# Ten tables looked up by matmul instead of eleven, a ring of marks, and three gather buffers in a recommendation tower

**Trace summary.** One profiled execution on the slowest core, in us unless ns is written; L12 is line 12 of the kernel. 1 busy time (PEld: TensorE's weight loads), 2 busy tenths in 40 slices (PEclk: granted clock), 3 DMA queues, 4 the chain that ended last, 5 costly groups with the idle time before them and its releaser, 6 DMA issues.

```text
span 434.8 us, 14369 instructions
## 1 busy us (share of the span) xinstructions
PE 387.4 (89%) x6336; PEld 335.5 (77%) x6336; DVE 283.3 (65%) x829; ACT 162.5 (37%) x228; POOL 233.1 (54%) x244
## 2 busy tenths in 40 slices
PE   0765856899899999999999999999899999999998
PEld 0754744899779887888779887898689877899876
DVE  2999835786459927697359937598159945597220
ACT  3645222243453235432443235332443324533322
POOL 5777777327747744576537746476446746320000
PEclk9998985799999999999999999999999999999999
DMA  7955282123223322134113322133112422100000
GB/s 264 413 173 148 52 295 57 32 94 102 58 52 98 103 69 51 33 103 122 46 47 86 109 68 58 33 104 109 52 51 54 131 73 57 29 25 2 5 3 0
DMA packets 15903, 37.65 MB, mean 87 GB/s; under 512 B 5349, under 2 KB 7149, under 8 KB 15842
## 3 DMA queue, kind: packets, MB, share of 16 engines
q1 hardware_dynamic: 8162, 20.99, 14.0%
q0 software_dynamic: 7680, 15.74, 14.0%
HBM read 36.71 MB, written 0.01 MB: 84 GB/s over the span
## 4 chain that ended last, share of the span: by engine, by line
PE 55%; DVE 34%; issue 5%; DMA 4%; ACT 2%; SPq 0%; DVEq 0%
DVE marks L504 30%; PE flip_ps L322 18%; PE gram_ps L344 10%; PE mlp_ps L368 8%; PE flip_ps L304 7%; PE mlp_ps L377 6%; PE mlp_ps L370 3%; PE mlp_ps L396 2%; DMA id_cols<-ids_in_pairs 2%; DVE lo L512 2%; DMA feats<-small_rows 1%; PE pairs_ps L356 1%; DVE dots L482 1%; DVE pair_dots L490 1%; DMA hT<-small_rows 1%
## 5 line engine op out<-in xcount | busy, mean ns | idle before, releaser
L286 POOL DMA_INDIRECT emb<-tbl,idx x240 | 232.9, 970 | 150.3 <-PE flip_ps L304 50.2
L504 DVE TENSOR_SCALAR marks<-id_cols,row_no 125x256 fp32r<-125x256 f32 x768 | 231.4, 378 | 15.2 <-PE flip_ps L322 7.9
L322 PE MATMUL flip_ps<-marks,hi 125*128 125x256 f32 x768 | 195.7, 295 | 22.2 <-DVE marks L504 19.8
L322 PE MATMUL flip_ps<-marks,lo 125*128 125x256 f32 x768 | 186.0, 282 | 0.0
L322 PEld LDWEIGHTS flip_ps<-marks,hi 125*128 125x128 f32 x768 | 148.0, 193 | 38.4 <-issue 23.6
L322 PEld LDWEIGHTS flip_ps<-marks,lo 125*128 125x128 f32 x768 | 148.1, 193 | 0.0
L549 ACT COPY feats<-flip_ps 128x512 f32<-128x512 f32 (+1 forms) x48 | 52.2, 1088 | 141.3 <-PE flip_ps L322 134.8
L482 DVE STREAM_TRANSPOSE dots<-gram_ps 128x864 f32<-128x864 f32 (+1 forms) x32 | 25.3, 828 | 110.8 <-PE gram_ps L344 110.8
L344 PEld LDWEIGHTS gram_ps<-feats 128*27 128x27 f32 x4096 | 44.3, 107 | 29.5 <-issue 28.6
L344 PE MATMUL gram_ps<-feats 128*27 128x27 f32 x4096 | 52.5, 196 | 8.7 <-issue 6.4
L468 ACT COPY feats<-flip_ps 128x512 f32<-128x512 f32 x64 | 41.3, 660 | 39.6 <-PE flip_ps L304 39.5
(11 more groups left out here) (24 smaller groups left out, 77.9 us busy)
## 6 DMA issues: line engine op xcount, KB each, us to landing
id_cols<-ids_in_pairs SPq DMA_DIRECT2D x16, 512.0 KB, 3.8
emb<-tbl,idx POOLq DMA_INDIRECT x240, 2.6
id_cols<-ids_in_pairs SPq DMA_DIRECT2D x8, 384.0 KB
feats<-small_rows SPq DMA_DIRECT2D x4, 640.0 KB, 8.0
dots<-small_rows SPq DMA_DIRECT2D x2, 512.0 KB, 7.9
hT<-small_rows SPq DMA_DIRECT2D x2, 512.0 KB, 8.5
dense_sb<-dense_columns SPq DMA_DIRECT2D x8, 128.0 KB, 2.4
w1p_sb<-w_pairs SPq DMA_DIRECT2D x1, 702.0 KB
```

The costliest lines, as they stand in the source:

```text
L286: nc.gpsimd.indirect_dma_start(emb[:, v, (f - 1) * P:f * P], None, tables[order[f - 1]][:, :], bass.IndirectOffsetOnAxis(ap=idx[:, t, orde ...
L322: last = nc.tensor.matmul(flip_ps[:, m % FLIP_BANKS, 2 * (s % 2):2 * (s % 2) + 2, :], part[s][0:R[s], half * x + c, :], marks[0:R[s], h % ...
L504: last = nc.vector.tensor_scalar(marks[0:R[s], h % MARK_SLOTS, c, :], id_cols[0:R[s], s, :].bitcast(fp32), row_no[0:R[s], s, half * x + c: ...
```

**Timings so far.**

| what | value |
|---|---|
| time, median of 3 | 438.36 us |
| the profiled execution's own time | 436.59 us |
| its span | 434.8 us |
| TensorE busy | 387.4 us (89%) |
| VectorE busy | 283.3 us (65%) |
| GpSimd busy | 233.1 us (54%) |
| ScalarE busy | 162.5 us (37%) |
| marks in the chain that ended last | 30% of the span |
| mean granted TensorE clock | 0.973 of full speed |

**Reference program.**

```python
e = jnp.stack([tbl_0[ids[:, 0]], ..., tbl_25[ids[:, 25]]], axis=1)
combined = jnp.concatenate([dense[:, None, :], e], axis=1)          # 2048 x 27 x 128
inter = jnp.einsum('bfd,bgd->bfg', combined, combined)[:, TRIU_I, TRIU_J]
h = jnp.concatenate([dense, inter, dense], axis=1)                  # 2048 x 607
h = jnp.maximum(h @ W_top1 + b_top1, 0.0)                           # 512
h = jnp.maximum(h @ W_top2 + b_top2, 0.0)                           # 256
y = h @ W_top3
```

**Change tried.** Ten tables are looked up and sixteen gathered (256 indirect DMAs). The looked-up tables go smallest first, and have 86 chunks in a pair instead of 96. The marks lie in a ring of 28 chunks, so that the first seven half tables of the next pair can be marked ahead (four before). The ids arrive as int16 in one load a pair and VectorE compares them as they are; ScalarE's conversion to float32 is gone. There are three gather buffers instead of two, and each gather waits for a place in TensorE's program that is worked out from weights (`places_of`). The layer parts stand between other Gram parts, and some buffers change size.

```diff
-LOOKED_UP = 11
+LOOKED_UP = 10
-SLOTS = 2
+SLOTS = 3
+EARLY = 3
+PACE_LEAD = 0.7
-MARK_SLOTS = 4
+MARK_CHUNKS = 28
+    HALVES = 2 * LOOKED_UP
+    SIZES = [n // 2 for n in N_CHUNKS for _ in range(2)]
+    MARKS_AT = []
+    for size in SIZES:
+        at = MARKS_AT[-1] + SIZES[len(MARKS_AT) - 1] if MARKS_AT else 0
+        MARKS_AT.append(at if at + size <= MARK_CHUNKS else 0)
...
+    AHEAD = max(h for h in range(1, HALVES + 1) if sum(SIZES[:h]) <= MARK_CHUNKS)
...
-        id_cols = sb("id_cols", [P, LOOKED_UP, 2 * P], i32)
-        marks = sb("marks", [P, MARK_SLOTS, HALF_CHUNKS, 2 * P], fp32r)
+        id_cols = sb("id_cols", [P, LOOKED_UP, 2 * P], mybir.dt.int16)
+        marks = sb("marks", [P, MARK_CHUNKS, 2 * P], fp32r)
...
+        def places_of(i):
+            places = [(s_looked, HALVES * i + h + 1, 1.0) for h in range(HALVES)]
+            layers = [[(s_mm, STEPS * (i - 1) + q + 1, 1.9)] if i else [] for q in range(STEPS)]
...
         def pace(t, n):
-            i = (t - 2) // 2
-            if t < 4:
-                return None
-            if t % 2 == 0:
-                return s_looked, 2 * LOOKED_UP * i + n * 2 * LOOKED_UP // GATHERED
...
+            due = (GATHERED * t + n) / (2 * GATHERED) - PACE_LEAD
+            behind = [place[1:] for place in reached if place[0] <= due]
+            return behind[-1] if behind else None
...
             for i in range(1, pairs):
-                for g in range(COL_LOADS):
-                    sp.wait_ge(s_marked, 2 * LOOKED_UP * (i - 1) + 2 * columns_in(g).stop)
-                    load_columns(i, g)
+                sp.wait_ge(s_marked, HALVES * i)
+                load_columns(i, slice(0, LOOKED_UP))
...
+                if i < EARLY:
+                    for k in range(GROUPS):
+                        flip(2 * i, k)
...
-                weave(2 * i, FIRST)
+                weave(2 * i, range(0, 1))
                 first_layer(i - 1, range(1, 2))
-                weave(2 * i, SECOND)
+                weave(2 * i, range(1, 3))
+                first_layer(i - 1, range(2, 3))
+                weave(2 * i, range(3, 4))
+                first_layer(i - 1, range(3, H1C))
                 if i < last:
-                    first_layer(i - 1, range(2, 3))
-                    pair_rows(2 * i)
-                    first_layer(i - 1, range(3, H1C))
                     second_layer(i - 1, range(0, 1))
-                    weave(2 * i + 1, FIRST)
-                    second_layer(i - 1, range(1, 2))
-                    weave(2 * i + 1, SECOND)
+                    for part in range(4):
+                        gram(2 * i + 1, part)
+                        if i + 1 >= EARLY:
+                            flip(2 * i + 2, part)
+                        if part == 0:
+                            pair_rows(2 * i)
+                        if part == 1:
+                            second_layer(i - 1, range(1, 2))
                     third_layer(i - 1)
...
             for i in range(1, pairs):
                 lay_out(2 * i - 1)
-                for s in range(2, LOOKED_UP):
-                    mark_table(i, s)
+                for h in range(4 if i == 1 else AHEAD, HALVES):
+                    mark(i, h)
                 lay_out(2 * i)
                 if i + 1 < pairs:
-                    mark_table(i + 1, 0)
-                    mark_table(i + 1, 1)
+                    for h in range(AHEAD):
+                        mark(i + 1, h)
...
-            def make_numbers(i, g):
-                act.wait_ge(s_cols[g], 16 * (i + 1))
-                of = columns_in(g)
-                nc.scalar.copy(id_cols[:, of, :].bitcast(fp32), id_cols[:, of, :]).then_inc(s_numbers, 1)
```

More of the change, by code:

```diff
@@ L16 @@
 COLS = 4
+DENSE_PAIRS = 4
 COL_LOADS = -(-LOOKED_UP // COLS)
 LOOK_FIRST = 3
-SLOTS = 2
+SLOTS = 3
+EARLY = 3
+PACE_LEAD = 0.7
 FLIP_BANKS = 3
-MARK_SLOTS = 4
+MARK_CHUNKS = 28
 FEAT_PITCH = 28
@@ L37, in feature_order @@
     by_size = sorted(range(TABLES), key=lambda t: table_rows[t])
-    small = by_size[LOOKED_UP - 1::-1]
+    small = by_size[:LOOKED_UP]
     return [t for t in range(TABLES) if t not in small] + small
@@ L62, in tower, with marks_meet @@
     FIRST_CHUNK = [sum(N_CHUNKS[:s]) for s in range(LOOKED_UP)]
-    HALF_CHUNKS = -(-MAX_CHUNKS // 2)
+    HALVES = 2 * LOOKED_UP
[4 more added lines that the diff above has]
+        MARKS_AT.append(at if at + size <= MARK_CHUNKS else 0)
+    def marks_meet(g, h):
+        a, b = MARKS_AT[g], MARKS_AT[h]
+        return a < b + SIZES[h] and b < a + SIZES[g]
+    MARKS_BACK = [min(back for back in range(1, HALVES + 1) if marks_meet((h - back) % HALVES, h))
+                  for h in range(HALVES)]
+    AHEAD = max(h for h in range(1, HALVES + 1) if sum(SIZES[:h]) <= MARK_CHUNKS)
     assert H1C == 4 and H2C == 2 and GROUPS == 4
@@ L77, in tower @@
         idx = sb("idx", [P, tiles, TABLES], i32)
-        dense_sb = sb("dense_sb", [P, 2, 2 * P])
+        dense_sb = sb("dense_sb", [P, DENSE_PAIRS, 2 * P])
         emb = sb("emb", [P, SLOTS, GATHERED * P])
@@ L87, in tower @@
         dots = sb("dots", [P, G_EXT * QUAD])
-        pair_dots = sb("pair_dots", [P, 2, F, HALF])
+        pair_dots = sb("pair_dots", [P, F, HALF])
         xT = sb("xT", [P, CHUNKS, 2, P])
@@ L96, in tower @@
         hT = sb("hT", [P, H1C + H2C, 2 * P])
-        y_sb = sb("y_sb", [1, 2, 2 * P])
+        y_sb = sb("y_sb", [1, 2 * P])
         h1T, h2T = hT[:, 0:H1C, :], hT[:, H1C:H1C + H2C, :]
@@ L107, in tower @@
         places += [dots[:, :].rearrange("p (c d) -> p c d", d=P),
+                   w2_sb[:, :, :].rearrange("p c (u d) -> p (c u) d", d=P),
                    hT[:, :, :].rearrange("p c (u d) -> p (c u) d", d=P),
-                   w1p_sb[:, :, :].rearrange("p c (u d) -> p (c u) d", d=P),
-                   w2_sb[:, :, :].rearrange("p c (u d) -> p (c u) d", d=P)]
+                   w1p_sb[:, :, :].rearrange("p c (u d) -> p (c u) d", d=P)]
         PLACES = len(places)
@@ L114, in place @@
         def place(s):
-            return s if s < PLACES else s - PLACES + IN_FEATS
+            return s if s < PLACES else (IN_FEATS, PLACES - 2, PLACES - 1)[s - PLACES]
         def waiting(s):
@@ L130, in tower @@
         s_rows = sem("row_numbers_loaded")
-        s_numbers = sem("id_columns_made_fp32")
         s_cols = [sem(f"id_columns_loaded_{g}") for g in range(COL_LOADS)]
@@ L143, in tower @@
         s_found = sem("looked_up_groups_kept")
-        s_gram = sem("tiles_grammed")
+        s_gram = sem("gram_quarters")
         s_blocks = sem("dots_transposed")
@@ L151, in tower @@
         s_act = sem("mlp_activations")
-        s_out = [sem(f"out_stored_{b}") for b in range(2)]
+        s_out = sem("out_stored")
         block = ctx.enter_context(nc.Block())
@@ L173, in tower @@
             turns += [("look", i, k) for k in range(early)]
-            turns += [("flip", 2 * i, k) for k in range(GROUPS)] if i < 2 else []
+            turns += [("flip", 2 * i, k) for k in range(GROUPS)] if i < EARLY else []
             turns += [("look", i, k) for k in range(early, LOOK_GROUPS)]
             turns += [("flip", 2 * i + 1, k) for k in range(GROUPS)]
-            turns += [("flip", 2 * i + 2, k) for k in range(GROUPS)] if 1 <= i < pairs - 1 else []
+            turns += [("flip", 2 * i + 2, k) for k in range(GROUPS)] if EARLY <= i + 1 < pairs else []
         turn_of = {what: m for m, what in enumerate(turns)}
@@ L192, in tower, with woven, load_columns @@
         STEPS = H1C + H2C + 1
-        def pace(t, n):
-            i = (t - 2) // 2
-            if t < 4:
-                return None
-            if t % 2 == 0:
-                return s_looked, 2 * LOOKED_UP * i + n * 2 * LOOKED_UP // GATHERED
[L203 to L207, removed]
+        def places_of(i):
+            places = [(s_looked, HALVES * i + h + 1, 1.0) for h in range(HALVES)]
+            layers = [[(s_mm, STEPS * (i - 1) + q + 1, 1.9)] if i else [] for q in range(STEPS)]
+            def woven(t, part, with_flip):
+                flips = [(s_flip, GROUPS * (t + 1) + part + 1, 0.7)] if with_flip else []
+                return [(s_gram, 4 * t + part + 1, 0.8)] + flips
+            places += layers[0] + woven(2 * i, 0, True) + layers[1] + woven(2 * i, 1, True) + woven(2 * i, 2, True)
+            places += layers[2] + woven(2 * i, 3, True) + layers[3] + layers[4]
+            for part in range(4):
+                places += woven(2 * i + 1, part, EARLY <= i + 1 < pairs) + (layers[5] if part == 1 else [])
+            return places + layers[6]
+        reached = []
+        for i in range(pairs):
+            spent, whole_pair = 0, sum(place[2] for place in places_of(i))
+            for signal, value, length in places_of(i):
+                spent += length
+                reached.append((i + spent / whole_pair, signal, value))
+        def pace(t, n):
+            due = (GATHERED * t + n) / (2 * GATHERED) - PACE_LEAD
```

(160 more changed lines are left out.)

2 lines of the change are left out of this document (removed).

**Forecast.** The prediction took the look-up stage as bound by VectorE's marks before and TensorE after. Savings of 27 us (pairs 2 to 6), 4.6 (pairs 1 and 7) and 4.4 (start-up) sum to 36, perhaps 2 more: 400 us, range 388 to 414.

**After the run.** Run time went down by 10.8%.

The changed kernel takes 390.78 us (median of 10, 389.70 to 393.81), the kernel before 438.35 us (median of 10); the ratio is 0.892, with a 95% interval of 0.889 to 0.894. The profiled execution of the changed kernel took 390.75 us, its span 388.8 us. The forecast was 400 us, 388 to 414.

A forecast was written before the change was run, and what follows sets the result against it.

The forecast's parts named there:

- The stage is bound by VectorE, and will be bound by TensorE at 20.7 us: Look-up stage of a middle pair: VectorE's marks done at about 19.3 us, TensorE about 20.7 us, losing about 5.4 us.
- 27 us in pairs 2 to 6, 4.6 in pairs 1 and 7: Look-up stages: about 5.4 us less each in pairs 2 to 6; 20 matmuls fewer each in pairs 1 and 7.
- The start-up loses 4.4 us, ten marks and a split: Start-up, taken as bound by marks and splits: ten marks and a split go, saving 4.4 us.
- One more transpose a tile costs about what the new places save, and perhaps 2 us are won: Each tile: added transpose about offsets waits saved by new places of layer parts and pair_rows; perhaps 2 us from shorter waits.
- The gathers stay hidden: GpSimd: 32 gathers 1.24 us apart need 40 us of a pair of about 44 us, with little to spare.
- The other side, a mark that takes twice as long from int16: Look-up stage: 58 marks of 0.62 us make it 37 us, kernel about 495 us; slower by over 1%: chance 0.05.

**Why the prediction was right, and which terms were mis-sized.**

The main cause of the 47.6 us gained (438.35 to 390.78 us) is that the look-up stage of a middle pair is no longer bound by VectorE's marks. It fell from 26.15 to 20.7 us in pairs 3 to 5 and to 20.9 us in pair 6, and over the six stages of pairs 2 to 7 by 27.0 us. Both halves of the cause are needed, fewer marks and more of them made ahead. With one table fewer in the kernel before and nothing else changed the stage was 23.2 us and marks still held it (408.4 us in all). With ten tables but only 20 marks made ahead in the changed kernel it was 22.3 to 22.7 us and marks held it again (400.1 us). With 28 marks made ahead but eleven tables in the changed kernel it was 23.2 us, with marks in the chain. So either half without the other gave 3.0 to 3.9 us of the 5.4. With 86 marks of which 28 are made ahead, VectorE's marks end 1.7 us before the stage does. The ten matmuls behind the last of them take 1.2 us of that, so a margin of about half a microsecond is left.

Point by point:

- *The stage is bound by VectorE, and will be bound by TensorE at 20.7 us.* Right: the stage took 20.71 us, the marks 0.308 us each. That the length fits so closely is luck: the 172 matmuls took 20.37 us, where 20.0 were forecast, and the transposes of pair_rows 0.33, where 0.7 were.
- *27 us in pairs 2 to 6, 4.6 in pairs 1 and 7.* The stages of pairs 3 to 6 are right to 0.2 us. Pair 2's stage gave 2.7 instead of 5.4 us, because four flips stand in it now that stood in the stretch before it.
- *The start-up loses 4.4 us, ten marks and a split.* Too small, the largest miss. Up to the first layer part, pair 1's look-up with it, 13.4 us went, where 6.7 were forecast (the 4.4 and 2.3 for pair 1's look-up). The marks of pair 0 ended 6.9 us earlier, at 47.87 instead of 54.79 us. The forecast took the removed work alone, but the chain of the kernel before also had a wait there: the eleventh table has to land where an earlier one lies, and ScalarE, which copies in program order, stood for it. With it stood the copies that empty TensorE's banks, the look-ups and, as only four half tables' marks have room, VectorE (start us, us, what ran):

```profile
35.22 3.71 DMA hT<-small_rows
...
38.96 1.04 ACT hi L609
40.00 1.02 ACT feats L549
...
41.06 0.99 PE flip_ps L304 x4
...
42.99 1.77 PE flip_ps L322 x8
...
44.86 2.62 DVE marks L504 x8
```

  VectorE was idle for 2.2 us of this. The changed kernel's chain is VectorE's own work there, without such a wait. Removing the table alone from the kernel before brought the first layer part from 105.72 to 94.43 us, so it accounts for 11.3 of the 13.4 us. Putting the eleventh table into the changed kernel brought the wait back (its load stands in the chain for 4.30 us) and the first layer part 11.3 us later. What makes the other 2.1 us was not run alone. The traces show a shorter path of the ids (VectorE stood 5.6 us for those of pair 1, 7.3 before, with ScalarE's conversion of 1.05 us gone) and four marks fewer ahead of the first lay_out.
- *One more transpose a tile costs about what the new places save, and perhaps 2 us are won.* Too small: the stretches outside the look-ups fell by 7.5 us in six pairs. With the layer parts, pair_rows and ScalarE's copies put back in the order of the kernel before, these stretches took 5.6 us more and the kernel 396.6 us, 5.8 more, and VectorE's lay_out, from the last Gram part to pair_rows, was on the path again. In the changed kernel TensorE has two layer parts and a Gram part to do meanwhile. The end pays 1.8 us for it: the layer parts that filled the last wait for lay_out have moved ahead, and 1.62 us of idle time without a releaser in the profile stand there in the chain (367.08 to 368.70). With the old order the end was 1.7 us shorter.
- *The gathers stay hidden.* Right: no wait of TensorE for a gather shows, and with two gather buffers instead of three the changed kernel took 392.4 us.
- *The other side, a mark that takes twice as long from int16.* It did not happen: 0.308 against 0.309 us. Its price, 495 us, counted the five middle stages alone; the 86 marks of the start-up, which stand in the chain too, would have come on top.

The forecast was 38 us, and the spans differ by 46.0: the start-up gave 6.7 us more and the stretches outside the look-ups 5.5 us more (7.5 against 2), the look-up stages 2.3 us less, and the end cost 1.8 us that were not seen. About 2.4 us of the second and the third of these, by estimate (four flips at 0.59 us each in the chain), are the flips that moved from the stretch of pair 1 into the stage of pair 2. Not run alone were these flips, the int16 ids, the order of the tables and the places that the gathers wait for.

The Trainium skill's page "Perfetto Trace Analysis", section "Optimization Strategy", says that the most-contended engine can change between regimes of a kernel, and that the gaps are to be sought on that engine within the regime. This case agrees: VectorE is busy 65% of the span and yet sets the end in 23.9 busy us of a 26.15 us stage.

**What to carry to other kernels.**

Read the limit of each stage from the chain of waits, not from busy shares: here TensorE was 98% busy (25.67 of 26.15 us) in a stage that VectorE paced. Where a producer is slower than its consumer in one stage and idle in the next, a deeper ring lets it work ahead, and how deep is a sum of two rates; take the work away as well if it still doesn't fit. Before sizing a start-up by the work that goes, follow its chain once for waits that go with it, and put work of the waiting engine between a producer and its turn, but look at what the end of the kernel loses by it.

**What the runs showed of the hardware.**

TensorE's clock fell in the start-up. Stretches of 12 us of the kernel before from 60 us on (stretch, its length, busy us of TensorE, of its weight loads, of VectorE, ScalarE and GpSimd, granted clock, share of the DMA engines, GB/s):

```profile
60.00:72.00 12.00, 5.72 (x227) 4.38 (x227) 9.14 (x24) 5.27 (x7) 9.26 (x10) 0.57 0.42 142
72.00:84.00 12.00, 9.16 (x203) 8.73 (x203) 5.03 (x13) 0.48 (x1) 6.89 (x8) 0.57 0.18 47
84.00:96.00 12.00, 11.65 (x100) 11.04 (x99) 11.18 (x43) 5.73 (x8) 1.80 (x1) 1.00 0.12 46
```

With one table fewer in the kernel before, whose look-ups of pair 1 begin 8 us earlier, the second of these stretches had the full clock, and the first a mean of 0.53:

```profile
60.00:72.00 12.00, 6.39 (x268) 5.92 (x268) 6.83 (x14) 2.62 (x4) 8.96 (x11) 0.53 0.21 53
72.00:84.00 12.00, 12.00 (x104) 12.00 (x104) 11.84 (x39) 3.24 (x4) 9.16 (x10) 1.00 0.34 99
```

A mean of 0.57 is mostly the lower of the two levels, 1.2 GHz; in the first stretch of the kernel before TensorE was busy for less than half of the time. In the second it rose to 2.4 GHz while the look-ups of pair 1, from 78.73 us on, followed each other without a gap. At the lower level look-up matmuls followed each other after 0.21 us instead of 0.117: the first 80 of pair 1 took 10.77 us in the kernel before, where 80 at the full clock took 9.29, a cost of 1.5 us. The changed kernel did its look-ups of pair 1 at the full clock. The Trainium skill's page "TensorE: Matmul & The Clock Gate", section "What's actually happening", says that the throttled state is the default and that activity releases it; the trace agrees, with a mean of 0.57 in the stretch with 5.72 busy us of 12 and 1.00 in the last one, with 11.65.

A mark's time was the same from int16 as from float32 ids, 0.308 and 0.309 us for 256 columns, in stages in which GpSimd issued a gather every 1.24 us. It was not the same in every stage. In the look-up stage of the last pair of the kernel before, GpSimd issued only five gathers, and the same 76 marks took 20.79 us instead of 23.48, 0.274 us each:

```profile
378.72 20.79 DVE L504 TENSOR_SCALAR marks<-id_cols,row_no 125x256 fp32r<-125x256 f32 x76 [0.34 <-PE flip_ps L322]
```

No mark was in the chain there, and the stage took 23.4 us instead of 26.15. In the changed kernel with eleven tables, in the look-up stage during which GpSimd stood in one gather for 14.49 us, 68 marks took 18.34 us, 0.270 us each. So the price of a mark went with the gathers beside it; why is not shown, but a mark priced in a stage without gathers would have been too cheap by a tenth.

One indirect DMA of 240 stood for 14.49 us on GpSimd in one execution of the kernel with eleven tables, and the cause stays open.
